# Keys on the partitions, queries expanded, the MLP branch folded, expert biases as one product: a conditioned block and four experts on one Trainium2 core

## The edit

- Layer norm: the first one handles both groups in one pass of 8 columns. All square roots, and the inverses behind them, become Ln, a wait on ACT's own semaphore, and Exp, with two calls that preload a table: one with Ln and Exp, one with gelu. Group 1's later norms use powers of -0.5 on POOL, and the gate's exponential becomes a power on POOL.
- Attention: keys stay on the partitions and queries are expanded, half on DVE (2 of 4 tiles) and half on ACT (4 scaled copies), so the scores come out with keys on the partitions and weigh the values without a transpose. The values are set by four POOL copies a group into a block matrix cleared at the start; no trip through memory. Output tokens come out in another order, and a copy of x in that order (`xres`) is loaded, with 16 small transfers for its norms.
- MLP: PE forms W1 W1', W1 b1, W1 W2 and b1 W2 once (`fold_mlp`); a group needs one 512-column product (`gram`), a product of 4 tiles (`feed_forward`) and a quadratic form (`quadratic`) for the norm. The hidden row, its squares and the rate spread go.
- Experts: biases enter as a product of 5 rows in the shared expert's down layer (`token_rows` makes its weights). Group 0 takes the shared expert second. Up layers are cut in chunks and down layers in halves in PE's list. Up weights are loaded first; splits 0 and 4 come before the values, 1 after, 2 and 3 between group 1's powers.
- Order: group 1's attention runs before group 0's output projection; group 1's first branch runs after group 0's x3.

The core of the diff:

```diff
 @block.sync
...
+load_rows(R_QKV, R_BO)
+load_rows(R_BO, R_END)
+load_up(0)
+sp.wait_ge(ln_vals[0], nth(LN_VALS, "mean"))
+for t in range(TG):
+    for b in range(BT):
+        sp.dma_start(xsq[t * S:(t + 1) * S, b, :], st[b * S:(b + 1) * S, 0, 1, t::TG],
+                     allow_slow_non_contiguous=True).then_inc(s["xsq_in"], 16)
+for e in SEQ[0][1:]:
+    load_up(e)
 sp.dma_start(wo[:], w_o).then_inc(s["wmlp_in"], 16)
...
 @block.vector
...
 def log_factor(k):
...
     link(nc_v.copy_predicated(q(11), q(7).bitcast(u32), q(6)))
-    link(nc_v.reciprocal(q(12), q(11)))
-    link(nc_v.tensor_tensor(q(12), q(12), q(12), ALU.mult))
-    nc_v.scalar_tensor_tensor(q(13), q(12), 1e-6, mv[:, j, T(g), 1], ALU.mult,
-                              ALU.add).then_inc(s["vals"][g], 1)
+    link(nc_v.tensor_tensor(q(12), q(11), q(11), ALU.mult))
+    nc_v.tensor_tensor(q(13), q(12), mv[:, j, NT(k), 1], ALU.mult).then_inc(ln_vals[k], 1)
...
+def stage_squares(g, j):
+    v.wait_ge(s["sq_done"][g], 2 * (j + 1) * TG)
+    nc_v.tensor_scalar(st[:, j, 9:11, T(g)], st[:, j, 20:22, T(g)], TINY, None, ALU.add).then_inc(s["vals"][g], 1)
...
+def weigh_gram(g):
+    v.wait_ge(s["gy_mm"][g], 1)
+    nc_v.tensor_tensor(gy[:, g, :], bk(g, 0)[:, :], yT[:, g, :], ALU.mult).then_inc(s["gy_ready"][g], 1)
...
 @block.scalar
...
+def norms(k):
+    q = lambda i: st[:, min(k, 1), i, NT(k)]
+    a.wait_ge(ln_vals[k], nth(LN_VALS, "mean"))
+    link(act(q(9), q(1), ACT.Ln, scale=float(D)))
+    act(q(4), q(9), ACT.Exp, scale=-0.5)
+    act(q(2), q(9), ACT.Exp, scale=0.5).then_inc(ln_funcs[k], 1)
...
 def head_norms(g):
-    act(heads[:, g, 1, :], heads[:, g, 0, :], ACT.Sqrt, bias=tiny).then_inc(s["funcs"][g], 1)
+    link(act(heads[:, g, 1, :], heads[:, g, 0, :], ACT.Ln, bias=tiny))
+    act(heads[:, g, 2, :], heads[:, g, 1, :], ACT.Exp, scale=-0.5).then_inc(s["funcs"][g], 1)
...
 @block.gpsimd
...
+        nc_p.memset(vblk[:, T(g)], 0.0).then_inc(s["vz_ready"][g], 1)
...
+def root_squares(g, j):
+    p.wait_ge(s["vals"][g], nth(VALS[g], f"sq{j}"))
+    nc_p.tensor_tensor(st[:, j, 22:24, T(g)], st[:, j, 9:11, T(g)],
+                       root[:].unsqueeze(2).broadcast_to([P, 2, TG]), ALU.pow).then_inc(s["funcs"][g], 1)
...
+def place_v(g):
+    p.wait_ge(s["v_ready"][g], 1)
...
+    for b in range(BT):
+        rows32 = slice(b * S, (b + 1) * S)
+        nc_p.tensor_copy(vblk[rows32, T(g), :, b, 0:HD],
+                         qkv[rows32, T(g), 2 * D:3 * D].rearrange("p t (h d) -> p t h d", d=HD)) \
+            .then_inc(s["vblk_ready"][g], 1)
...
 @block.tensor
...
+def fold_mlp():
+    pe.wait_ge(s["wmlp_in"], 32)
+    for c in range(FC):
+        last = mm(bk(1, 0)[:, 0:M_END], wf[:, c, M_G:M_G + D], wf[:, c, :], start=c == 0, stop=c == FC - 1)
...
+def gram(g):
...
+    mm(bk(g, 0)[:, :], fold[:, M_G:M_G + D], yT[:, g, :], start=True, stop=True).then_inc(s["gy_mm"][g], 1)
...
+def quadratic(g):
     for t in range(TG):
+        mm(bk(g, 3)[:, t:t + 1], yT[:, g, t * P:(t + 1) * P], fold[:, M_B1:M_B1 + 1], start=True, stop=True)
+    pe.wait_ge(s["gy_ready"][g], 1)
+    for t in range(TG):
+        last = mm(bk(g, 3)[:, TG + t:TG + t + 1], gy[:, g, t * P:(t + 1) * P], ones[:], start=True, stop=True)
...
+UP_BANKS = [[0, 1, 2, 0] + [2, 0] + [1, 2, 0] * 5, [0, 1, 2] * 7]
+DOWN_BANKS = [[[1, 1]] + [[3, 3]] * E, [[3, 3]] * E + [[3, 0]]]
...
+        if before:
+            pe.wait_ge(s["moe_h"][g], before[-1] + 1)
+        if k and b in DOWN_BANKS[g][0]:
+            pe.wait_ge(s["moe_acc"][g], 1)
...
```

1184 lines of the change are left out of this document (646 added, 538 removed).

## The computation

```python
x = x + L0(x, cond)          # x: 32 x 32 x 128, cond: 32 x 128
x = x + L1(x, cond)

# L0: a block in hyperbolic space; logmap0/expmap0 scale a vector by arctanh / tanh of its norm
sh1, sc1, g1, sh2, sc2, g2 = split(cond @ w_ada + b_ada, 6)
xm = expmap0(layer_norm(logmap0(x)) * (1 + sc1) + sh1)
q, k, v = (to_heads(expmap0(logmap0(xm) @ w + b)) for w, b in qkv)        # 16 heads of 8
o = expmap0(softmax(logmap0(q) @ logmap0(k).T / sqrt(8)) @ logmap0(v))
x = mobius_add(x, expmap0(g1 * logmap0(plin(from_heads(o), w_o, b_o))))
xm = expmap0(layer_norm(logmap0(x)) * (1 + sc2) + sh2)
x = mobius_add(x, expmap0(g2 * logmap0(plin(plin(xm, w_f1, b_f1), w_f2, b_f2))))   # no nonlinearity between but the norms

# L1: gate logits from means over three segments, two of four experts by weight, a shared expert
for e in range(4): out += w_be[:, e] * mask[e] * (gelu(c @ ew1[e] + eb1[e]) @ ew2[e] + eb2[e])
out += gelu(c @ sw1 + sb1) @ sw2 + sb2
```

## Baseline

| | us |
|---|---|
| median of 3 runs (lowest, highest) | 202.51 (201.61, 202.55) |
| profiled execution, its span | 202.0 |
| busy: PE, PEld, DVE | 143.9, 117.0, 127.0 |
| busy: ACT, POOL | 104.3, 49.7 |

### Its profile

The page is one execution under the profiler, slowest core; times in us unless marked ns, Lnnn a source line. Parts: engine busy times, 40 slices in busy tenths (PEclk is TensorE's granted clock), DMA queues, the critical chain, the costliest instruction groups (busy, mean ns, idle before and its releaser), DMA issues.

```text
span 202.0 us, 3395 instructions
## 1 busy us (share of the span) xinstructions
PE 143.9 (71%) x1252; PEld 117.0 (58%) x1252; DVE 127.0 (63%) x455; ACT 104.3 (52%) x227; POOL 49.7 (25%) x47
## 2 busy tenths in 40 slices
PE   0345957528186037598592399899899999999994
PEld 0324543327064036357281248689699798999994
DVE  0866589889839977545988999676446450221531
ACT  2366331462623577505955855998834974522400
POOL 0500004046019701000202053020001004999400
PEclk9999988856955555555879557999999999999999
DMA  6908001540499000000000000000000000000012
...
DMA packets 10432, 9.71 MB, mean 48 GB/s; under 512 B 768, under 2 KB 8352, under 8 KB 10416
## 3 DMA queue, kind: packets, MB, share of 16 engines
...
q10 hardware_dynamic: 464, 0.55, 0.9%
...
## 4 chain that ended last, share of the span: by engine, by line
PE 49%; DVE 35%; ACT 8%; issue 3%; DMA 2%; POOL 2%; ACTq 0%; DVEq 0%
PE bank L1244 18%; PE bank L1228 4%; PE bank L1230 4%; PE bank L1229 4%; PE bank L1070 4%; PE bank L1164 3%; DVE qkv L463 3%; PE bank L1100 3%; PE bank L1158 2%; DMA col<-cols 2%; PE bank L1194 2%; PE bank L1082 2%; DVE qkv L468 2%; DVE prob L538 2%; POOL st L994 2%
## 5 line engine op out<-in xcount | busy, mean ns | idle before, releaser
L632 DVE SCALAR_TENSOR_TENSOR xn<-bank,wtok,xn 128x128 f32<-128x128 f32 x32 | 9.0, 344 | 22.0 <-PE bank L1244 21.9
L878 ACT ACTIVATE probT<-bank,col 128x512 f32<-128x512 f32 x24 | 15.6, 688 | 9.1 <-PE bank L1230 9.0
L1133 PE MATMUL bank<-cst,prob 128*128 128x128 f32 x32 | 7.4, 424 | 14.6 <-ACT prob L792 14.6
L1228 PE MATMUL bank<-x3hi,whi 128*128 128x512 f32 x40 | 16.9, 422 | 0.7 <-ACT probT L878 0.7
L1164 PE MATMUL bank<-yT,wf 128*128 128x512 f32 x16 | 12.9, 913 | 4.7 <-DVE yT L360 4.2
L1230 PE MATMUL bank<-x3lo,whi 128*128 128x512 f32 x40 | 15.7, 391 | 0.0
L1229 PE MATMUL bank<-x3hi,wlo 128*128 128x512 f32 x40 | 15.6, 391 | 0.0
L1133 PEld LDWEIGHTS bank<-cst,prob 128*128 128x128 f32 x32 | 6.6, 227 | 15.3 <-ACT prob L792 15.3
L878 ACT ACTIVATE prob<-bank,col 128x512 f32<-128x512 f32 x16 | 10.8, 689 | 8.6 <-PE bank L1230 8.6
L1244 PE MATMUL bank<-vexp,prob 128*128 128x128 f32 x128 | 15.0, 276 | 0.0
L1244 PEld LDWEIGHTS bank<-vexp,prob 128*128 128x128 f32 x128 | 14.8, 192 | 0.3
...
## 6 DMA issues: line engine op xcount, KB each, us to landing
...
```

Source lines behind the costliest of these rows:

```text
L878: act(hT[e % 2][:, g, c, :], bk(g, (e * FC + c) % 3)[:, :], ACT.Gelu_apprx_tanh, bias=col[:, K_EB1 + e * FC + c:K_EB1 + e * FC + c + 1]).t ...
L1133: last = tr(bk(g, n)[:, t * P:(t + 1) * P], prob[:, g, n, t * P:(t + 1) * P], ident)
L1228: mm(z, hi[:, c * P:(c + 1) * P], xhi, start=True, stop=False)
```

## A guess before measuring

Bound by group 0's serial chain (121 us), then a PE queue of ten expert layers; stages 53.8 + 37.5 + 6.4 + 83.7 + 2.9 = 184.3, median 0.5 above: 184.8 us, range 175 to 195.

## On the chip

Change in run time: -5.0%.

The changed kernel takes 192.5 us (median of four, 190.9 to 193.3) where the kernel before took 202.5 beside it: a ratio of 0.950, 95% interval 0.944 to 0.956. Some executions of either kernel run longer at a lower granted clock, and the second ratio leaves these out: it rests on two of the six (187.9 and 189.0), where the medians of all give 0.951. The kernel is faster by 5 to 7%, within the range predicted and 7.7 us above the number. The profile is that of the execution of 192.9 us, one of the longer ones.

The account below looks back on a forecast made before the run.

Parts of the forecast that it names:

- A: Stage from the start to group 0's first branch: 53.8 us forecast, 59.8 before.
- B: Stage from group 0's first branch to its x3, through the MLP: 37.5 us forecast, 61.6 before.
- The MLP's clock: Bound on group 0's MLP on PE: half clock taken; full clock would be 4 us less.
- C: Stage from group 0's x3 to the first expert pass: 6.4 us forecast, 3.6 before.
- D: PE queue of expert layers: 83.7 us forecast, 74.1 before; 75.2 of work at full clock, plus waits and half clock.
- D, the wait: PE waits 4.2 us for the third gelu, behind a table load and group 1's norms on ACT; 0.9 for the transpose behind.
- D, the clock behind the wait: PE's queue starts at half clock and drops to it in the gelu wait: 3.4 us for both.
- half-clock rival: PE idles so often in the expert queue that 1.2 GHz is granted: up to 222 us, slower; chance 0.04.
- 75 us of PE work behind it, at 1.00: Sign to look for: after the one PE gap of some 4 us, the expert queue runs at full clock.
- D, the biases: Eight bias products in PE's expert queue, priced at 1.8 us.
- Group 1 binds: Rival: POOL's powers, late splits and value placing make group 1's x3 miss its PE turn: 193.3 us; chance 0.18.
- The terms left at nothing: Costs taken as 0: sixteen small SP copies (up to 14 us), clearing value blocks, down layers in halves (-0.5 to 2).

Follow-up runs that it names:

- e2: The changed kernel with all four gelus of group 0's first layer on ACT ahead of the logarithm table load and group 1's norms: 193.6 us (one run).
- e11: The changed kernel measured once more with no edit: median 192.4 us of six (187.9 to 193.0), ratio 0.934 to the kernel before.
- e1: The changed kernel with 16 unread 512-column passes put on PE behind group 0's first up layer, to fill the wait: 193.3 us (one run).
- e3: The changed kernel without the products that add the experts' biases in the shared expert's down layer, biases left out of the result: 191.2 us (one run).
- e6: The changed kernel with only its order changed from group 0's x3 on (x3 parts, gelus, gate weights, small products, POOL's last split): 189.4 us, ratio 0.933.
- e4: The changed kernel with POOL's split of one expert's up weights moved from before group 0's first branch to beside it: 190.9 us (one run).
- e12: The changed kernel with only group 1's first branch, squares, norm and tanh put back ahead of group 0's second branch: 186.5 us, ratio 0.920.
- e5: The changed kernel with unread 512-column passes put on PE where it waits (20, 26 and 24), no order changed: 189.7 us, ratio 0.933.
- e8: The changed kernel with a down layer's bias products set ahead of all its weight products, not one before each token tile: 190.5 us.

## Looking back

### Why the prediction was right in sign, and 7.7 us off

- *A and B, the serial part.* Right, though the sum of B is 0.15 short (its parts up to the clamp add to 82.55, not 82.4). The branch took 3.07 us by the forecast's own row, and no operation in it was over 0.35. The MLP's clock was put down as half, "or full, -4". Both exist: from the transposes of the modulated input to the hidden norm the same code took 10.0 us where the clock rose near 73 (the profile of the changed kernel, e2, e11) and 13.0 where it stayed at half (e1, e3, e6). With half clock throughout, e1 and e3 need 37.1 us for stage B against the 37.5 of the forecast; the 34.2 of this profile are the other end. What each part of the change gave of B's 27.4 us was not tested by undoing it, but for POOL's hold (e4) and the deferral (e12).
- *The deferral of group 1's branch.* The prediction counted it with the 16 us of group 1 that left group 0's path. Of that, the branch itself is 2.7 us of VectorE in the changed kernel; put back into VectorE's idle time ahead of x3 it costs group 0 0.7 (e12), while behind x3 it delays the first pass by 1.9. The stage's sum was right, and this part of its reason was not: the deferral saves next to nothing there and is paid in C.
- *C.* 5.9 for 6.4, the sum of the same parts; POOL's power of 1.64 was covered by the gate's sums.
- *D, the wait.* 4.2 forecast, 4.22 measured, by luck. The prediction had no second table load: the gelu was done some 10.1 us behind the first pass instead of 8.2. PE's start, at half clock, took up the difference. And it put 0.9 for the transposes, which had none.
- *D, the clock behind the wait.* This step failed. It was priced at 3.4 for the start and the wait together; the start took 2.8 more than at full clock (four chunks and the gate, 3.0 at full clock, 5.87 measured), the stretch behind the wait 6.0 more than at full clock (17.2 against 11.2 in e5). 5.4 us missed. The half-clock rival had the mechanism with the old queue's evidence against it; it came true for some 18 us of PE's work in the queue, and for 8.8 of the 37 us that it would cost. The sign "75 us of PE work behind it, at 1.00" did not come true.
- *D, the biases.* 1.8 forecast, 4.9 measured (e3): 3.1 missed. The price was that of eight short products by themselves; the break in the stream of the down layer, shown by e8, was not counted.
- Of D's 9.8, clock and biases are 8.5 and the waits -0.3; some 1.6 is not accounted for (an up and a down layer together take 6.38, 132.34 to 138.72, where 6.31 were taken, which makes 0.7 of it in ten layers).
- *Group 1 binds.* The number of this rival, 193.3, is near the result, but its mechanism is not the cause. The chain of the changed kernel does run through group 1 at the end of its second branch:

```profile
138.90 1.14 DVE qkv L563 x4
140.22 0.87 DVE xn L572 x3
141.09 1.05 DVE xn L698 x4
142.27 2.02 PE bank L1394 x16
```

  but x3 is ready where PE's turn comes, and the addition behind it costs PE 0.47. The same 0.47 stands in every profile that keeps PE's order there, with x3 of group 1 at 133.8 (e5) as at 141.8 (e3). A late split held two small operations of VectorE just there (its cast the first, its subtraction the second; such take 0.16), 1.1 us in all.

```profile
135.43 0.58 DVE L401 TENSOR_SCALAR st<-st 128x4 f32<-128x4 f32 x1
...
136.48 0.88 DVE L546 TENSOR_TENSOR st<-st 128x4 f32<-128x4 f32 x1 [0.27 <-ACT st L971]
```

  The slack was forecast at 1.1 and is none; it binds for half a microsecond.
- *The terms left at nothing* were right. The sixteen copies took 10.3 us of SP and nothing on group 0's path waited (POOL's second split waited for its weights behind them, to 21.7). The clearing of the value blocks took POOL 2.0 each and ended before the first split's transfer. A down layer in halves takes 1.78 and 1.81 (142.27 and 146.56), as a whole 3.49.
- *The table loads.* The rows of the changed kernel say again that the next activation follows at once: ACT's timeline at the second tanh.

```profile
83.27 1.28 ACT L971 ACT_TABLE_LOAD   x1
84.56 0.20 ACT L971 ACTIVATE st<-st 128x4 f32<-128x4 f32 x1
```

  Tanh had its load at both places, as taken. The drain that the Trainium skill adds to a switch (ScalarE: Activation LUTs, What ACT_TABLE_LOAD costs) is not in these rows.
- *Around the span.* The forecast put the median 0.5 above the span, from one profile and the runs beside it. In the changed kernel the time is 2.1 to 2.2 above its own span in each of four executions. The profiled execution of the kernel before was therefore probably a long one, about 204, which no row shows; its times were 200.3 to 206.3 in the later comparisons. That is 1.6 us of the miss.
- *The range.* That the time lies in it is in part luck. Its high end of 195 came from group 1's chain and from the halves, and neither took the time; and B's 3.3 us, nearly all of it clock, stand against a third of what D missed. The two shortest executions (187.9 and 189.0) are 3 and 4 us above the number; no profile shows how they differ.
